# Attention steps issued by whole units, with the maxima products spread along a concave line

## The chip, the cores and the metric

The program runs on one core of a Trainium2 chip. A core has a matrix engine (TensorE, PE in the profile, with its weight loads as PEld), a vector engine (VectorE, DVE), a scalar engine (ScalarE, ACT), GpSimd (POOL) and a queue engine that issues most DMAs (SyncE, SP). Each engine takes its own instructions in order and waits on semaphores that the others raise. The metric is the device time of one execution in microseconds.

## The reference, cut to what matters

```python
x = x + 0.5 * ffn0(layernorm(x))
x = x + attention0(layernorm(x))        # 2048 tokens, 16 heads of 16, causal, ALiBi
x = x + 0.5 * ffn0(layernorm(x))
x = x + 0.5 * ffn1(layernorm(x))
x = x + attention1(layernorm(x))        # the same shape, RoPE and biases
x = x + 0.5 * ffn1(layernorm(x))

attn = softmax(q @ k.T / 4 + alibi + causal)
y = (attn @ v) @ W_o
```

Only the two attentions are touched. In each, every head needs the largest score of each query, the exponentials of the scores less that maximum, their sum, and their product with the values.

## The kernel before, in words

One attention goes through 16 **steps**: four query groups of 512 queries, each for four groups of four heads (`STEPS`). Step `st` works through **units**: a unit is one tile of 128 keys for four heads. Query group `qb` has 4(qb + 1) units a step, so its steps have 4, 8, 12 and 16 units, 160 in all; `first[st]` is a step's first unit. The first four units of a step are on the diagonal: their queries are 512, 384, 256 and 128 wide, and two small mask products (tile `tri`) go ahead of each score product. The others are **full units**, 512 wide. The four steps of query group 1 are steps 4 to 7, those of group 2 are 8 to 11, and those of group 3 are 12 to 15; the last one, the **tail** (units 144 to 159), has a loop of its own.

Three chains run beside each other.

- **Scores.** `scores(un, half)` (L1170) makes the transposed scores of two heads, in two halves of the array at once. Score `i` (four a unit) goes into one of three PSUM banks and waits until ScalarE has finished exponential `i - 3`. `exps` (L1533) writes the probabilities of one head to SBUF.
- **Values.** `values(un, half)` (L1187) multiplies the probabilities by the values, for four heads at once, in eight instructions of 256 queries for each half; it waits until the unit's four exponentials are done. It needs all rows of the array. A unit of at most 256 queries has only one half.
- **Maxima**, for steps to come. `max_products(k)` (L1140) makes the scores of 128 queries against up to 512 keys for two heads, into one of two slots of two PSUM banks each (`open_slot`); VectorE reduces them (L1348), which frees the slot. Every (qb + 1)-th product is on the diagonal, has the mask products (L1137), and is 128 to 512 keys wide. When a step's maxima are complete, VectorE negates them, GpSimd splits them, TensorE turns them (`maxima_rows`, L1197), ScalarE copies them and a DMA writes them into rows of `qt`, which the step's scores then read. When a step's values are complete, ScalarE copies them out (`copy_out`), TensorE turns them (`output`, L1205) and VectorE normalises them; both kinds of turning take a slot too.

The order on each engine is written out by a loop over `p`, two half steps for each unit. `due(p)` says how many maxima products stand ahead of place `p`: a step's maxima spread evenly over the places from `maxima_place(st - 1)` to `maxima_place(st)`, which is four units ahead of the step. Since steps of one group need more products than those of the group before, the count for a unit jumps from 2 to 3 (4 in group 0) where the products of the next group begin. A half step on TensorE is: two scores, the maxima products due, a turning if one is due there, and one half of the values of the unit three half steps back.

Of the kernel before, what the change touches and what calls it, by code (L numbers as in the profile page):

```python
# [35 lines left out]
KD = D // P  # L36
# [7 lines left out]
NG = HEADS // HG  # L44
# [920 lines left out]
def attention_phase(nc, g, name, rope, a, qx, splits, small, loads=()):  # L965
# [8 lines left out]
    with ExitStack() as ctx:  # L974
# [27 lines left out]
        NS = len(STEPS)  # L1002
# [3 lines left out]
            first.append(first[-1] + TPB * (qb + 1))  # L1006
            mbase.append(mbase[-1] + HG // 2 * TPB * (qb + 1))
        UNITS = first[-1]
        LAG, LEAD = 3, 4
        AHEAD = (0, 0, 1, 1, 1, 1, 2, 2)  # L1010
        EARLY = mbase[1] + 2
        TAIL = first[NS - 1]
# [34 lines left out]
        def maxima_place(st):  # L1047

            return max(0, 2 * (first[st] - LEAD))

        def row_place(st):
            return maxima_place(st) + 2

        def out_place(st):

            return 2 * first[st + 1] + LAG + 1

        def due(p):

            for st in range(NS):  # L1060
                end = maxima_place(st)
                if p < end:
                    begin = maxima_place(st - 1)
                    return mbase[st] + -(-(mbase[st + 1] - mbase[st]) * (p - begin) // (end - begin))
            return mbase[NS]

        def max_item(k):

# [28 lines left out]
        def _(e):  # L1097
# [76 lines left out]
            def values(un, half):  # L1174
                st, u = where(un)
                kt, off = key_tile(st, u)
                tiles = first[st + 1] - first[st]
                cols = pv_halves(off)[half]
                if half == 0:
                    e.wait_ge(s.ex, 4 * un + 4)  # L1180
                    if u == 0 and st:
                        e.wait_ge(s.ose, st)
                if cols is None:
                    return
                lo, hi = cols
                for h in range(HG):
                    ins = e.matmul(g.ps[h * VW:h * VW + HD + 1, OB, lo:hi], g.v[:, kt, STEPS[st][1] * HG + h, :],  # L1187
                                   pr[:, un % PB, h, lo:hi], start=u == 0 and half == 0, stop=u == tiles - 1,
                                   skip_group_check=True)
                if hi == BLK:  # L1190
                    ins.then_inc(s.pv, 1)
# [88 lines left out]
            maxima_rows(0)  # L1280
            for k in range(EARLY, due(0)):
                max_products(k)
            for p in range(2 * TAIL):
                scores(p // 2, p % 2)
                for k in range(due(p), due(p + 1)):
                    max_products(k)
                for st in range(1, NS):
                    if p == row_place(st):
                        maxima_rows(st)
                for st in range(NS - 2):  # L1290
                    if p == out_place(st):
                        output(st)
                if p >= LAG:
                    values((p - LAG) // 2, (p - LAG) % 2)
                if p >= 2 * TAIL - KD:
                    turn(0, p - 2 * TAIL + KD)
            for un in range(TAIL, UNITS):
                u = un - TAIL
                b, q = divmod(u, TPB + 1)
                scores(un, 0)  # L1300
                scores(un, 1)
                if 1 <= q and b < NB - 1:
                    project(b, q - 1)
                if q == 0 and 0 < b < NB - 1:
                    turn(b, 1)
                if u:
                    values(un - DELAY, 0)
                values(un - DELAY, 1)
                if q == 2:
                    turn(b + 1, 0)  # L1310
                if u == 3:
                    output_transposes(NS - 2, open_shared("Y14"))
                    released["Y14"] = (s.mx, read)
# [23 lines left out]
        def _(e):  # L1337
# [89 lines left out]
            ring += 1  # L1427
            for k in range(EARLY, due(0)):
                maxima(k)
            for p in range(2 * TAIL):  # L1430
                for k in range(due(p), due(p + 1)):
                    maxima(k)
                for st in range(1, NS):
                    if p == row_place(st):
                        ring += 1
                for st in range(NS - 2):
                    if p == out_place(st):
                        normalise(st, slot_bank(ring))
                        ring += 1
            split_turned(0, 0)  # L1440
            split_turned(0, 1)
            residual(0, 0, shared_bank("O00"))
# [68 lines left out]
        @block.scalar  # L1511
        def _(e):
            kv.scalar(e)
            ring = EARLY - mbase[1]

            def rows(st, bank):

                e.wait_ge(s.ct, st + 1)
                if st:
                    e.wait_ge(s.cdma, 32 * st)  # L1520
                psb = g.ps[:, bank, :].bitcast(BF16)
                e.activation(ctt[:, :], psb[0:MROWS * HG, 0:BLK], ACT.Copy).then_inc(s.ctc, 1)

            def exps(un, half):
                st, u = where(un)
                off = key_tile(st, u)[1]
                for x in range(2):
                    h = 2 * half + x
                    i = 4 * un + h
                    e.wait_ge(s.st, i + 1)  # L1530
                    if h == 0 and un >= PB:
                        e.wait_ge(s.pv, un - PB + 1)
                    e.activation(pr[:, un % PB, h, off:BLK], g.ps[:, score_bank(i), off:BLK], ACT.Exp,  # L1533
                                 scale=HD ** -0.5).then_inc(s.ex, 1)

            def copy_out(st):
                e.wait_ge(s.pv, first[st + 1])
                if st:
                    e.wait_ge(s.ot, st)
                e.activation(osb[:, :], g.ps[:, OB, :], ACT.Copy).then_inc(s.ose, 1)  # L1540

            rows(0, slot_bank(ring))
            ring = due(0) - mbase[1] + 1
            for p in range(2 * TAIL):
                exps(p // 2, p % 2)
                ring += due(p + 1) - due(p)
                for st in range(1, NS):
                    if p == row_place(st):
                        rows(st, slot_bank(ring))
                        ring += 1  # L1550
                for st in range(NS - 2):
                    if p == out_place(st):
                        ring += 1
                    if p == 2 * first[st + 1] + LAG - 1:
                        copy_out(st)
            for un in range(TAIL, UNITS):
                exps(un, 0)
                exps(un, 1)
                if un == TAIL + 1:
                    copy_out(NS - 2)  # L1560
            copy_out(NS - 1)
            e.wait_ge(s.po, 2 * (NB - 1))
            for half in range(2):
                e.wait_ge(s.yt, KD * NB + half)
                e.activation(out_parts(NB - 1, KD - 1)[0][:, HALVES[half]], g.ps[:, shared_bank(f"U{half}"), HALVES[half]],
                             ACT.Copy).then_inc(s.yhi, 1)
# [205 lines left out]
```

## Time and profile before

| What | us |
|---|---|
| median of three executions (1669.83 to 1676.87) | 1671.06 |
| the profiled execution, own time | 1678.49 |
| its span | 1676.7 |
| TensorE busy in the span | 1521.5 (91%) |
| VectorE busy | 1243.0 (74%) |
| ScalarE busy | 945.6 (56%) |
| score exponentials of the first attention begin, end | 237.5, 678.4 |
| those of the second | 1050.3, 1510.0 |

Busy time of TensorE counts pipelined matmuls whose ends are modelled, so a stretch with a busy share near one can still contain time in which the array waits. Where an order is in question, what counts is the distance from one start to the next in the timeline. The stretches below are cut where the first exponential of a step begins. PEclk is the granted TensorE clock, 1.00 for 2.4 GHz and 0.50 for 1.2 GHz.

### The profile page before, as it was taken

The page shows a single profiled execution, that of the slowest core. Times are in us where ns is not written, and L with a number is a line of the kernel's source. Part 1 is how long each engine was busy: PE and PEld are TensorE (multiplying, and loading weights), DVE is VectorE, ACT ScalarE, POOL GpSimd, SP SyncE. Part 2 cuts the span into 40 slices and gives each one's busy share as a digit, 9 for nine tenths or more (in the row PEclk, how much of TensorE's full clock was granted, in tenths as well). Part 3 has the DMA queues.
Part 4 walks back from the last instruction along what each step waited for, and adds up shares of the span by engine and source line. Part 5 has one row for each costly group of instructions (what it writes and reads, how often), then busy time and mean ns, then how long its engine had stood idle before and what let it go on. Part 6 is the DMA issues. An engine that isn't in the chain of part 4 may idle for free. (4 is left out here: it accounts for less than half of the span.)

```text
span 1676.7 us, 32231 instructions
## 1 busy us (share of the span) xinstructions
PE 1521.5 (91%) x13116; PEld 950.9 (57%) x13116; DVE 1243.0 (74%) x1741; ACT 945.6 (56%) x1893; POOL 207.6 (12%) x275
## 2 busy tenths in 40 slices
PE   2798878999999999999899698999999999998997
PEld 0687754444434445688688576544344344456886
DVE  7765457888898883575588886687788988635897
ACT  5454334758768887565344322455577788763442
POOL 0243000000000000166001032000000001120000
PEclk9998968999999999999899897698799999999999
DMA  5000959000000000200100066841110000000000
GB/s 216 26 0 10 182 151 129 26 25 21 19 14 13 2 2 2 76 1 1 38 1 1 15 134 192 101 62 43 30 42 25 13 12 2 2 1 1 13 13 26
DMA packets 38195, 70.58 MB, mean 42 GB/s; under 512 B 5490, under 2 KB 13298, under 8 KB 37236
## 3 DMA queue, kind: packets, MB, share of 16 engines
q1 hardware_dynamic: 38052, 68.58, 18.0%
q8 instruction: 101, 1.65, 0.4%
q14 instruction: 42, 0.34, 0.1%
HBM read 48.90 MB, written 22.15 MB: 42 GB/s over the span
## 5 line engine op out<-in xcount | busy, mean ns | idle before, releaser
L1348 DVE TENSOR_REDUCE l_att_maxima<-psum 128x2 f32<-128x1024 f32 (+3 forms) x640 | 665.3, 1063 | 150.6 <-PE psum L1140 142.2
L1533 ACT ACTIVATE l_att_probs<-psum 128x512 f32<-128x512 f32 (+3 forms) x1280 | 603.8, 533 | 267.1 <-PE psum L1170 246.5
L1187 PE MATMUL psum<-l_att_probs,l_att_v 128*17 128x256 f32 (+2 forms) x4608 | 354.1, 384 | 0.5
L1170 PE MATMUL psum<-l_att_qt,l_kt 51*128 51x512 f32 (+6 forms) x1280 | 321.1, 464 | 6.7 <-ACT l_att_probs L1533 6.7
L1140 PE MATMUL psum<-l_kt,l_att_qt 59*128 59x512 f32 (+7 forms) x1280 | 289.5, 431 | 5.2 <-DVE l_att_maxima L1348 3.4
L1170 PEld LDWEIGHTS psum<-l_att_qt,l_kt 59*128 59x128 f32 (+1 forms) x1280 | 138.7, 193 | 157.7 <-ACT l_att_probs L1533 148.2
L1187 PEld LDWEIGHTS psum<-l_att_probs,l_att_v 128*17 128x17 f32 x4608 | 81.7, 96 | 144.6 <-issue 91.5
L1140 PEld LDWEIGHTS psum<-l_kt,l_att_qt 59*128 59x128 f32 (+1 forms) x1280 | 141.7, 204 | 19.4 <-DVE l_att_maxima L1348 17.7
L358 PE MATMUL psum<-xh,w_ternary 128*128 128x512 f32 x256 | 104.0, 406 | 21.0 <-PEq L165 16.3
L1137 PE MATMUL psum<-tri 64*128 64x128 bf16 x1024 | 90.4, 242 | 22.0 <-DVE l_att_maxima L1348 16.3
L1488 POOL CAST l_att_crow<-l_att_cneg 128x16 bf16<-128x16 f32 x32 | 8.1, 253 | 814.9 <-DVE l_att_cneg L1358 814.9
L358 PE MATMUL psum<-xl,w_ternary 128*128 128x512 f32 x256 | 102.6, 401 | 0.0
L1168 PEld LDWEIGHTS psum<-tri 64*128 64x128 bf16 x1024 | 33.7, 96 | 101.4 <-ACT l_att_probs L1533 63.7
L358 PE MATMUL psum<-xh,l_kt 128*128 128x512 f32 x256 | 84.0, 401 | 3.8 <-DVE xl L156 2.5
L1168 PE MATMUL psum<-tri 64*128 64x128 bf16 x1024 | 83.0, 230 | 3.2 <-DMA l_att_qt<-l_att_ct 3.0
L135 POOL TENSOR_TENSOR rstd<-var,mhalf 128x4 f32<-128x4 f32 x24 | 24.7, 1028 | 416.9 <-DVE var L119 416.7
L1137 PEld LDWEIGHTS psum<-tri 64*128 64x128 bf16 x1024 | 36.1, 103 | 61.6 <-DVE l_att_maxima L1348 34.1
L358 PEld LDWEIGHTS psum<-xh,w_ternary 128*128 128x128 f32 x256 | 49.2, 192 | 33.8 <-issue 18.7
L358 PE MATMUL psum<-xh,wgu_h 128*128 128x512 f32 x128 | 52.7, 412 | 6.5 <-PEq L77 4.0
L358 PEld LDWEIGHTS psum<-xh,l_kt 128*128 128x128 f32 x256 | 48.8, 191 | 16.1 <-issue 4.4
L358 PEld LDWEIGHTS psum<-xl,w_ternary 128*128 128x128 f32 x256 | 49.2, 192 | 10.7
L358 PE MATMUL psum<-xl,wgu_h 128*128 128x512 f32 x128 | 52.1, 407 | 0.0
(209 smaller groups left out, 2477.9 us busy)
## 6 DMA issues: line engine op xcount, KB each, us to landing
l_kt<-qk_scratch SPq DMA_DIRECT2D x48, 256.0 KB, 10.0
qk_scratch<-l_att_kv_parts SPq DMA_DIRECT2D x22, 512.0 KB, 7.9
l_att_qt<-qk_scratch SPq DMA_DIRECT2D x168, 64.0 KB
qk_scratch<-y SPq DMA_DIRECT2D x10, 512.0 KB, 12.9
set_raw<-in_w_gu SPq DMA_DIRECT2D x2, 1024.0 KB, 6.9
y<-in_w_gu SPq DMA_DIRECT2D x1, 2048.0 KB, 7.6
y<-in_rope SPq DMA_DIRECT2D x8, 256.0 KB, 5.8
l_att_w_raw<-in_w_gu SPq DMA_DIRECT2D x4, 512.0 KB
```

What stands on the lines that cost most here:

```text
L135: e.tensor_tensor(g.rstd[:, :], g.var[:, :], g.mhalf[:, :], ALU.pow).then_inc(s.rstd, 1)
L358: ins = e.matmul(g.ps[:, slots[c] + half, :], w_up[w][:, k, col:col + P], xp[x][:, k, :], start=k == 0 and q == 0, stop=k == KD - 1 and q ...
L1137: e.matmul(g.ps[:, bank + x, w - P:w], g.tri[half, (2 + m) * P:(3 + m) * P], g.tri[half, m * P:(m + 1) * P], start=m == 0, stop=False, ski ...
L1140: e.matmul(g.ps[:, bank + x, 0:w], qt[rows_of(x), pair, t * P:(t + 1) * P], g.kt[rows_of(x), pair, c * BLK:c * BLK + w], start=c < qb, sto ...
L1168: e.matmul(g.ps[:, score_bank(i), off:off + P], g.tri[rows, c * P:(c + 1) * P], g.tri[rows, (2 + c) * P:(3 + c) * P], start=c == 0, stop=F ...
L1170: e.matmul(g.ps[:, score_bank(i), off:BLK], g.kt[rows_of(x), hp, kt * P:(kt + 1) * P], qt[rows_of(x), hp, off:BLK], start=u >= TPB, stop=True,
L1187: ins = e.matmul(g.ps[h * VW:h * VW + HD + 1, OB, lo:hi], g.v[:, kt, STEPS[st][1] * HG + h, :], pr[:, un % PB, h, lo:hi], start=u == 0 and ...
L1348: e.tensor_reduce(mp[:, st % 2, 2 * p:2 * p + 2, t, c], g.ps[:, bank:bank + 2, 0:w], AX.X, ALU.max).then_inc(s.mx, 1)
L1488: e.tensor_copy(cr[:, 0], whole).then_inc(s.cp, 1)
L1533: e.activation(pr[:, un % PB, h, off:BLK], g.ps[:, score_bank(i), off:BLK], ACT.Exp, scale=HD ** -0.5).then_inc(s.ex, 1)
```

## The change

The loop runs over whole units up to the tail. TensorE issues two scores, up to two maxima products (`AHEAD_OF_VALUES`), the other two scores, the turnings that are due, both halves of the values of the unit before, and then the maxima products left over. ScalarE makes a unit's four exponentials ahead of a row copy or a copy out, VectorE follows the order of the products. The output of a step is turned one unit sooner. The count of maxima products up to query group 1 is as before; from there `due` is the upper line over the same corner points, so that no unit has more than three. The two turnings of `y` (`turn(0, k)`) and the last half of values move across the border to the tail.

```diff
-        LAG, LEAD = 3, 4
+        LEAD = 4
+        AHEAD_OF_VALUES = 2
...
-        def row_place(st):
-            return maxima_place(st) + 2
-
-        def out_place(st):
-
-            return 2 * first[st + 1] + LAG + 1
+        def row_unit(st):
+
+            return maxima_place(st) // 2 + 1
+
+        def out_unit(st):
+
+            return first[st + 1] + 1
+
+        corners = [(maxima_place(st), mbase[st + 1]) for st in range(NS)]
...
-            for st in range(NS):
-                end = maxima_place(st)
-                if p < end:
-                    begin = maxima_place(st - 1)
-                    return mbase[st] + -(-(mbase[st + 1] - mbase[st]) * (p - begin) // (end - begin))
-            return mbase[NS]
+            for (a, c), (b, d) in zip(corners[:NG - 1], corners[1:NG]):
+                if p < b:
+                    return c + -(-(d - c) * max(0, p - a) // (b - a))
+            late = corners[NG - 1:]
+            return max([-(-((d - c) * (p - a) + c * (b - a)) // (b - a)) for a, c in late for b, d in late if a <= p < b],
+                       default=mbase[NS])
+
+        def due_in(un):
+
+            items = range(due(2 * un), due(2 * un + 2))
+            return items[:AHEAD_OF_VALUES], items[AHEAD_OF_VALUES:]
...
-            for p in range(2 * TAIL):
-                scores(p // 2, p % 2)
-                for k in range(due(p), due(p + 1)):
+            for un in range(TAIL):
+                before_values, after_values = due_in(un)
+                scores(un, 0)
+                for k in before_values:
                     max_products(k)
+                scores(un, 1)
                 for st in range(1, NS):
-                    if p == row_place(st):
+                    if un == row_unit(st):
                         maxima_rows(st)
                 for st in range(NS - 2):
-                    if p == out_place(st):
+                    if un == out_unit(st):
                         output(st)
-                if p >= LAG:
-                    values((p - LAG) // 2, (p - LAG) % 2)
-                if p >= 2 * TAIL - KD:
-                    turn(0, p - 2 * TAIL + KD)
+                if un:
+                    values(un - 1, 0)
+                    values(un - 1, 1)
+                for k in after_values:
+                    max_products(k)
+            for k in range(KD):
+                turn(0, k)
             for un in range(TAIL, UNITS):
...
                 if u:
                     values(un - DELAY, 0)
-                values(un - DELAY, 1)
+                    values(un - DELAY, 1)
...
+                exps(un, 0)
+                exps(un, 1)
+                ring += len(before_values)
```

What TensorE issues in two full units of a step of query group 3 (step 13, units 6 and 7), before the change: scores read `l_att_qt,l_kt`, maxima products `l_kt,l_att_qt`, values `l_att_probs,l_att_v`; `tri` is a mask.

```order
L1170 MATMUL psum<-l_att_qt,l_kt 128x512 x2
L1140 MATMUL psum<-l_kt,l_att_qt 128x512 x2
L1187 MATMUL psum<-l_att_probs,l_att_v 17x256 x4
L1170 MATMUL psum<-l_att_qt,l_kt 128x512 x2
L1140 MATMUL psum<-l_kt,l_att_qt 128x512 x2
L1187 MATMUL psum<-l_att_probs,l_att_v 17x256 x4
```

And in the changed kernel, for the same two units, where the second has a diagonal product:

```order
L1179 MATMUL psum<-l_att_qt,l_kt 128x512 x2
L1149 MATMUL psum<-l_kt,l_att_qt 128x512 x4
L1179 MATMUL psum<-l_att_qt,l_kt 128x512 x2
L1196 MATMUL psum<-l_att_probs,l_att_v 17x256 x8
L1179 MATMUL psum<-l_att_qt,l_kt 128x512 x2
L1149 MATMUL psum<-l_kt,l_att_qt 128x512 x2
L1146 MATMUL psum<-tri 128x128 x4
L1149 MATMUL psum<-l_kt,l_att_qt 128x256 x2
L1179 MATMUL psum<-l_att_qt,l_kt 128x512 x2
L1196 MATMUL psum<-l_att_probs,l_att_v 17x256 x8
```

The first half of the values no longer stands between a unit's two pairs of scores; both maxima products stand there instead.

A full unit of query group 1 (step 6, unit 6) on TensorE, before, with three maxima products, two of them in a row:

```order
L1170 MATMUL psum<-l_att_qt,l_kt 128x512 x2
L1140 MATMUL psum<-l_kt,l_att_qt 128x512 x4
L1187 MATMUL psum<-l_att_probs,l_att_v 17x256 x4
L1170 MATMUL psum<-l_att_qt,l_kt 128x512 x2
L1137 MATMUL psum<-tri 128x128 x4
L1140 MATMUL psum<-l_kt,l_att_qt 128x384 x2
L1187 MATMUL psum<-l_att_probs,l_att_v 17x256 x4
```

The same unit and the first score of the next in the changed kernel:

```order
L1179 MATMUL psum<-l_att_qt,l_kt 128x512 x2
L1146 MATMUL psum<-tri 128x128 x4
L1149 MATMUL psum<-l_kt,l_att_qt 128x512 x4
L1179 MATMUL psum<-l_att_qt,l_kt 128x512 x2
L1196 MATMUL psum<-l_att_probs,l_att_v 17x256 x8
L1179 MATMUL psum<-l_att_qt,l_kt 128x512 x2
```

It has two products now, since the line has moved some to earlier steps of the group, each of which carries 18 instead of 16.

A full unit of query group 2 that has a third product (step 10, unit 8) in the changed kernel, with the start of the unit behind it:

```order
L1179 MATMUL psum<-l_att_qt,l_kt 128x512 x2
L1149 MATMUL psum<-l_kt,l_att_qt 128x512 x2
L1146 MATMUL psum<-tri 128x128 x4
L1149 MATMUL psum<-l_kt,l_att_qt 128x256 x2
L1179 MATMUL psum<-l_att_qt,l_kt 128x512 x2
L1196 MATMUL psum<-l_att_probs,l_att_v 17x256 x8
L1149 MATMUL psum<-l_kt,l_att_qt 128x512 x2
L1179 MATMUL psum<-l_att_qt,l_kt 128x512 x2
L1149 MATMUL psum<-l_kt,l_att_qt 128x512 x4
```

The third stands behind the values, and only one pair of scores lies between it and the next two.

## Rows read from the trace of the kernel before

**Rows 1.** the first line of the profile page.

```profile
span 1676.7 us, 32231 instructions
```

**Rows 2.** busy time by stretch: groups 1 to 3, group 1 of attention two.

```profile
core 0: us, PE busy (x) PEld busy (x) DVE busy (x) ACT busy (x) POOL busy (x), PEclk, DMA share, GB/s
294.40:385.80 91.40, 85.41 (x991) 39.87 (x988) 76.60 (x85) 62.12 (x136) 4.04 (x16) 0.98 0.08 24
385.80:515.70 129.90, 124.49 (x1396) 53.73 (x1390) 114.30 (x117) 97.13 (x201) 4.04 (x16) 1.00 0.06 18
515.70:637.10 121.40, 119.45 (x1310) 49.85 (x1308) 101.83 (x100) 98.14 (x198) 3.02 (x12) 1.00 0.02 6
1110.40:1213.50 103.10, 97.81 (x990) 43.90 (x988) 76.87 (x85) 62.42 (x137) 4.02 (x16) 0.83 0.12 34
```

**Rows 3.** the same view, steps 5 and 11 of attention one.

```profile
315.20:336.20 21.00, 20.31 (x250) 9.58 (x248) 16.95 (x20) 15.43 (x35) 1.00 (x4) 1.00 0.09 25
480.90:515.70 34.80, 32.60 (x355) 13.79 (x352) 31.92 (x33) 24.40 (x51) 1.01 (x4) 1.00 0.05 16
```

**Rows 4.** timeline, a full unit of step 12 (start, duration, engine, ...).

```profile
540.23 0.50 PE L1170 MATMUL psum<-l_att_qt,l_kt 59*128 59x512 f32 x2
...
540.56 0.40 PE L1140 MATMUL psum<-l_kt,l_att_qt 59*128 59x512 f32 x2
...
540.76 2.31 ACT L1533 ACTIVATE l_att_probs<-psum 128x512 f32<-128x512 f32 x4 [0.26 <-PE psum L1170]
...
540.89 0.63 PE L1187 MATMUL psum<-l_att_probs,l_att_v 128*17 128x256 f32 x8
...
541.03 2.45 DVE L1348 TENSOR_REDUCE l_att_maxima<-psum 128x2 f32<-128x1024 f32 x2 [0.26 <-PE psum L1140]
...
542.67 0.50 PE L1170 MATMUL psum<-l_att_qt,l_kt 59*128 59x512 f32 x2
```

**Rows 5.** timeline, unit 4 of step 13, no values between its scores.

```profile
566.26 0.50 PE L1170 MATMUL psum<-l_att_qt,l_kt 59*128 59x512 f32 x2
...
566.60 0.40 PE L1140 MATMUL psum<-l_kt,l_att_qt 59*128 59x512 f32 x2
...
566.80 2.06 ACT L1533 ACTIVATE l_att_probs<-psum 128x512 f32<-128x512 f32 x4 [0.97 <-PE psum L1170]
...
566.84 0.39 PE L1170 MATMUL psum<-l_att_qt,l_kt 59*128 59x512 f32 x1
...
567.45 0.49 PE L1170 MATMUL psum<-l_att_qt,l_kt 59*128 59x512 f32 x1 [0.22 <-ACT l_att_probs L1533]
```

**Rows 6.** timeline, unit 12 of step 14, in which no maxima product is left.

```profile
626.45 0.50 PE L1170 MATMUL psum<-l_att_qt,l_kt 59*128 59x512 f32 x2
...
628.06 0.63 PE L1187 MATMUL psum<-l_att_probs,l_att_v 128*17 128x256 f32 x8
...
628.62 0.50 PE L1170 MATMUL psum<-l_att_qt,l_kt 59*128 59x512 f32 x2
```

**Rows 7.** timeline, a whole unit of value products in the tail.

```profile
643.21 1.06 PE L1187 MATMUL psum<-l_att_probs,l_att_v 128*17 128x256 f32 x16
...
644.19 0.66 PE L1228 MATMUL psum<-consts,y 128*128 128x128 f32 x4
```

**Rows 8.** timeline of VectorE, reductions that run back to back in step 11.

```profile
482.55 6.88 DVE L1348 TENSOR_REDUCE l_att_maxima<-psum 128x2 f32<-128x1024 f32 x6 [0.22 <-PE psum L1140]
```

**Rows 9.** busy time by stretch, first five units of step 13.

```profile
555.69:568.45 12.76, 12.54 (x161) 5.82 (x157) 11.60 (x13) 8.55 (x22) 0.00 (x0) 1.00 0.00 1
```

**Rows 10.** timeline, the turning of an output in step 13.

```profile
561.59 0.65 PE L1205 MATMUL psum<-consts,l_att_o 128*128 128x128 f32 x4
562.17 0.41 PE L1187 MATMUL psum<-l_att_probs,l_att_v 128*17 128x256 f32 x4
```

**Rows 11.** groups by form, exponentials of attention one, widest and narrowest of four.

```profile
L1533 ACT ACTIVATE l_att_probs<-psum 128x512 f32<-128x512 f32 x447 | 238.6, 597 | 69.5 <-PE psum L1170 59.1
...
L1533 ACT ACTIVATE l_att_probs<-psum 128x128 f32<-128x128 f32 x64 | 14.2, 275 | 19.5 <-PE psum L1170 19.5
```

More of the change, by code:

```diff
@@ L1429, in _ @@
                 maxima(k)
-            for p in range(2 * TAIL):
-                for k in range(due(p), due(p + 1)):
+            for un in range(TAIL):
+                before_values, after_values = due_in(un)
+                for k in before_values:
                     maxima(k)
                 for st in range(1, NS):
-                    if p == row_place(st):
+                    if un == row_unit(st):
                         ring += 1
                 for st in range(NS - 2):
-                    if p == out_place(st):
+                    if un == out_unit(st):
                         normalise(st, slot_bank(ring))
                         ring += 1
+                for k in after_values:
+                    maxima(k)
             split_turned(0, 0)
@@ L1543, in _ @@
             ring = due(0) - mbase[1] + 1
-            for p in range(2 * TAIL):
-                exps(p // 2, p % 2)
-                ring += due(p + 1) - due(p)
+            for un in range(TAIL):
+                before_values, after_values = due_in(un)
+                exps(un, 0)
+                exps(un, 1)
+                ring += len(before_values)
                 for st in range(1, NS):
-                    if p == row_place(st):
+                    if un == row_unit(st):
                         rows(st, slot_bank(ring))
@@ L1551, in _ @@
                 for st in range(NS - 2):
-                    if p == out_place(st):
+                    if un == out_unit(st):
                         ring += 1
-                    if p == 2 * first[st + 1] + LAG - 1:
+                    if un == first[st + 1]:
                         copy_out(st)
+                ring += len(after_values)
             for un in range(TAIL, UNITS):
```

## The prediction

> **What bounds the kernel now.** I read the page first: 1676.7 us of span [rows 1], 1678.5 for the profiled execution. The two attentions' unit loops hold some 900 us of it, and nothing outside them changes. Then I cut the first attention's loop by query group and asked for busy time [rows 2]. Groups 1, 2 and 3 (steps 4 to 14) take 91.4, 129.9 and 121.4 us, and TensorE is busy for 85.4, 124.5 and 119.5 of them. So TensorE seems to be the bound, most of all in group 3 (98%). But VectorE is not far behind (114.3 of 129.9 in group 2), and within a group the steps differ: step 5, with two maxima products a unit, takes 21.0 us; step 11, where there are three in many units, is held by VectorE, 31.9 busy of 34.8, with TensorE at 32.6 [rows 3]. That unevenness is what the line is to remove.
>
> The timeline says what busy time hides. A full unit with two wide products takes 2.44 us from score to score (540.23 to 542.67) [rows 4]: twice scores, product, values, at 0.33, 0.33 and 0.56. In that order the second pair of scores comes 1.22 after the first. Its second member needs the first exponential, which starts 0.53 after the scores (540.23 to 540.76) and takes 0.6. Where the values between the pairs are missing, the reader sees that wait alone: scores at 566.26, product at 566.60, third score at 566.84, and the fourth only at 567.45, released by the exponential [rows 5]. So a unit's fourth score cannot start sooner than 1.19 after its first. Before, 1.22 hides this by 0.03.
>
> **The full unit after the change.** The order is scores, two products, scores, sixteen value products. Without waits it is 0.33 to the first product, 0.24 to the second and 0.24 to the third score (566.60 to 566.84 has such a step between score and product that use the array alike; I take it for product after product too, from 0.2 to 0.33), and then the scores, and the values. But three steps end at 0.81, and the fourth score starts at 1.19: 0.38 of waiting in every full unit, and the values are queued behind it in order. What follows can be read where no product is left: from the first score to the values behind the fourth is 1.61 (626.45 to 628.06) [rows 6]. Sixteen value products take 0.98 to the next operation (643.21 to 644.19) [rows 7], against two times 0.56 before; joining the halves gains 0.14. The full unit is 1.61 + 0.98 = 2.59, whether its products are wide or on the diagonal, since either fits into the 0.38. Before it was 2.44 with wide products and somewhat more with a diagonal one. That is a loss of 0.1 to 0.15 on each full unit that was not held by VectorE.
>
> VectorE can add to this. With both products side by side, a unit's second one needs the slot of the second reduction of the unit before. From a first product that is 0.47 (540.56 to 541.03), one reduction behind another, the second's own 1.22, and about 0.05 to start again. Six reductions back to back take 6.88 [rows 8], so one follows another at (6.88 - 1.22) / 5 = 1.13. The sum is 2.87, and the next second product comes a unit and 0.24 later: a unit under 2.63 waits. Full units just meet it.
>
> **The narrow units.** The first five units of a step have narrower scores or values; in step 13 they take 12.76 together [rows 9]. After the change each is the same chain: score to fourth score, score to values 0.42 with the mask products (0.1) and less for fewer queries, then the values by their width. The turning of an output adds 0.58 (561.59 to 562.17) [rows 10] to unit 1. The exponential takes 0.60 at 512 queries and 0.28 at 128 [rows 11], two widths lie between. This gives 1.25 + 0.52 + 0.98 = 2.75; 1.10 + 0.46 + 0.58 + 0.98 = 3.12; 0.93 + 0.40 + 0.78 = 2.11; 0.77 + 0.34 + 0.55 = 1.66; and 1.19 + 0.42 + 0.34 = 1.95. Together 11.6, a gain of 1.2. But the last three are 0.5, 1.0 and 0.7 short of the 2.63 that VectorE wants. Diagonal reductions are shorter, so I charge half of these 2.2 us: 1.1, between 0 and 2.2. The gain is then nothing.
>
> **The sum, for one attention.**
> - Group 3, steps 12 to 14. A step is 11.6 + 1.1 + 11 x 2.59 + 0.3 for turning the maxima rows = 41.5, against 121.4 / 3 = 40.5. In step 14 the last four units have no products; they ran at 2.17 (626.45 to 628.62) and go to 2.59, some 1.3 more. The last half of the values (0.56) leaves for the tail's side and comes back there in a joined form. Together +3.5.
> - Group 2, steps 8 to 11. 11.6 + 1.1 + 7 x 2.59 + 0.3 = 31.1. The line gives each step 25 or 26 products in 12 units, so two units have a third behind the values: 0.3 each, and since three reductions take 3.4 in a unit of 2.9, the next unit waits some 0.5. That makes 32.7 a step, 130.8 in all against 129.9: +0.9. Steps 8 and 9 pay what 10 and 11 gain.
> - Group 1, steps 4 to 7. Half of the reductions are diagonal, so I take 0.7 in place of 1.1: 11.6 + 0.7 + 3 x 2.59 + 0.3 + two third products at 0.3 and 0.35 of waiting = 21.7. Four are 86.8, less 0.6 since step 4 begins with a narrow unit's values: 86.2, against 91.4. That is -5.
> - Group 0. The counts are the same up to step 2, the steps wait for the keys' DMA, and step 3 has one product more. I take 0, from -2 to +2.
>
> So one attention is at -0.6, within 5 either way: what the line brings in group 1 the order of the full units takes back in group 3. The copies of ScalarE come after a unit's four exponentials instead of between them; they fit into what ScalarE idles, 0.9 a unit (24.4 busy of 34.8 in the 12 units of step 11), so they cost nothing; uncovered, two of 0.6 in each of 15 steps would cost 36 us. The row DMA leaves about 1 us later of the three units that it has.
>
> The second attention has the same order, but in group 1 it takes 103.1 at a granted clock of 0.83, where the first takes 91.4 at 0.98 [rows 2]. Of these 11.7 us between none and all go with the change. Part of this time lies in the stretches where VectorE holds TensorE, which the line removes, but the clock also falls in step 5, which has none: I take 3. Against its own 1678.5 the changed execution is then 1678.5 - 1.2 - 3 = 1674.3. The median of the runs lies 7.4 below the profiled one: 1667 for the median, -0.2%.
>
> **Rivals.**
> - *The clock comes back* (faster). If the whole 11.7 goes and not 3, the time is 1667 - 9 = 1658. For it: less waiting for VectorE where the clock fell. Against: the first attention waits in the same places and kept 0.98.
> - *The wait for the exponential is not seen* (faster). Then a full unit is 0.33 + 0.24 + 0.24 + 0.42 + 0.98 = 2.21, and the 73 that come behind a full unit in each attention gain 0.38 each: 55 us, 1612. The Trainium skill, "TensorE: Matmul & The Clock Gate", section "Part 2: What happens when you issue a matmul", speaks against it: only weight loads are pulled ahead and matmuls stay in program order, so the values cannot pass the waiting score. The row at 567.45 has the wait with work queued behind it.
> - *The slots hold every unit* (slower). Two products side by side need 2.63. If the fit of 2.59 + 0.24 to 2.87 fails, as it does behind a third product, the wait of one unit is handed on: 0.3 on each of 73 full units in two attentions, +44; from 0.06 a unit on it is a loss that can be measured. With half of them: 1689. For it: step 11 now, where VectorE is 92% busy and TensorE waits. Against: VectorE needs some 2.1 a unit on average, and the next narrow reduction gives the wait back.
> - *The clock falls in the steps with waits* (slower). Each full unit now has 0.38 of idle TensorE. If the second attention's groups 2 and 3, 251 us by the first's rows, lost what its group 1 loses now (11.7 on 91.4), that is 32; half of it gives 1683. The same page of the Trainium skill, section "A second HAM failure mode: psum-queue depth-cycling", says that short idles between groups of matmuls, when frequent, can make the clock swing between its two levels. Against: step 14's last units have such waits and group 3 ran at 1.00 [rows 2].
>
> **How the numbers follow.** A measurement of this kernel tells about 0.5%, 8.4 us, from no change. My forecast, 1660 to 1677, has 0.50; the clock that comes back 0.25; the unseen wait 0.04; the slots 0.12; the falling clock 0.09. A small part of the forecast lies beyond 8.4 on the fast side and part of the clock's case within it, so faster 0.32, same 0.50, slower 0.18. The range leaves out the unseen wait and the outer parts of the others: 1652 to 1685.
>
> **What would show it.** In the profile after, a full unit of step 12 at 2.59, with the fourth score 1.19 behind the first and idle time ended by the exponentials; sixteen value products 0.98 apart; steps 4 to 7 near 21.5 each and all alike; steps 8 to 11 near 33; steps 12 and 13 at 41 to 42. A full unit of 2.4 or less, or waits of products for reductions in most full units, would prove me wrong.

## The result and the profile after

The changed kernel is slower: 1700.09 us (1697.12 to 1703.44) against 1670.88 (1669.83 to 1676.87), a ratio of 1.0145, between 1.0114 and 1.0176. The experiments ran on two chips, where the kernel before had medians of 1673.9 to 1679.5; on one of them the changed kernel, run again, came to 1.0154 (1.0108 to 1.0199). The forecast was 1667, in a range of 1652 to 1685.

The first line of the page after, which answers to [rows 1]:

```profile
span 1701.7 us, 32231 instructions
```

The instructions are as many as before, and the span is 25.0 longer. Busy time by stretch after: groups 0 to 3 of attention one (group 3 without the tail), group 1 of attention two, then steps 5 and 11 of attention one; [rows 2, 3] have the same stretches before:

```profile
core 0: us, PE busy (x) PEld busy (x) DVE busy (x) ACT busy (x) POOL busy (x), PEclk, DMA share, GB/s
239.00:303.70 64.70, 56.25 (x604) 32.47 (x600) 39.76 (x52) 27.92 (x72) 4.01 (x16) 0.74 0.75 99
303.70:397.10 93.40, 83.47 (x998) 44.98 (x996) 74.96 (x85) 62.40 (x137) 4.02 (x16) 0.96 0.09 24
397.10:531.70 134.60, 124.66 (x1388) 64.16 (x1386) 111.55 (x115) 94.85 (x200) 4.03 (x16) 0.99 0.06 17
531.70:659.50 127.80, 121.54 (x1311) 60.12 (x1308) 98.08 (x99) 95.76 (x198) 3.02 (x12) 1.00 0.02 5
1137.30:1231.50 94.20, 85.17 (x998) 45.54 (x996) 74.89 (x85) 62.26 (x137) 4.01 (x16) 0.95 0.13 38
325.80:348.40 22.60, 20.50 (x262) 11.05 (x260) 18.07 (x21) 15.53 (x35) 1.00 (x4) 1.00 0.08 24
498.90:531.70 32.80, 30.75 (x346) 15.68 (x342) 27.18 (x28) 23.69 (x50) 1.01 (x4) 1.00 0.06 17
```

Group 0 before, which was not shown:

```profile
237.50:294.40 56.90, 49.66 (x598) 27.58 (x594) 39.56 (x51) 27.40 (x71) 4.01 (x16) 0.85 0.86 113
```

All groups of the first attention lose: 7.8, 2.0, 4.7 and 6.4, together 20.9. The second loses 3.4 in all (460.6 to 464.0): its group 1 falls from 103.1 to 94.2 as its clock rises from 0.83 to 0.95, and the other groups lose 12.1. In groups 2 and 3 of the first attention TensorE's busy time grows by only 0.2 and 2.1 us and in group 1 it falls, so the loss there is waiting. Not so in its group 0: there busy time grows by 6.6 of the 7.8, from 49.66 to 56.25, while the granted clock falls from 0.85 to 0.74. The line evens the steps as it should: step 11 falls from 34.8 to 32.8, and steps 8 and 9 rise.

The timeline of a full unit of step 12 after (start, duration, engine, line, operation), for [rows 4]:

```profile
557.24 0.50 PE L1179 MATMUL psum<-l_att_qt,l_kt 59*128 59x512 f32 x2
...
557.58 0.63 PE L1149 MATMUL psum<-l_kt,l_att_qt 59*128 59x512 f32 x4
...
558.05 0.88 PE L1179 MATMUL psum<-l_att_qt,l_kt 59*128 59x512 f32 x2
558.42 0.18 PEld L1179 LDWEIGHTS psum<-l_att_qt,l_kt 59*128 59x128 f32 x1 [0.42 <-ACT l_att_probs L1550]
...
558.85 1.06 PE L1196 MATMUL psum<-l_att_probs,l_att_v 128*17 128x256 f32 x16
559.84 0.19 PEld L1179 LDWEIGHTS psum<-l_att_qt,l_kt 59*128 59x128 f32 x2 [0.42 <-ACT l_att_probs L1550]
```

This is the forecast unit: the fourth score 1.18 behind the first, held by an exponential, values at 1.61, the next unit at 2.60. What was not forecast stands in the units with a turning. Unit 1 of step 12, with the output's turning (L1214):

```profile
534.69 2.09 DVE L1362 TENSOR_REDUCE l_att_maxima<-psum 128x2 f32<-128x1024 f32 x2 [0.34 <-PE psum L1149]
...
535.14 0.42 PE L1179 MATMUL psum<-l_att_qt,l_kt 59*128 59x384 f32 x1
...
535.98 0.66 PE L1214 MATMUL psum<-consts,l_att_o 128*128 128x128 f32 x4 [0.42 <-DVE l_att_maxima L1362]
...
536.56 1.06 PE L1196 MATMUL psum<-l_att_probs,l_att_v 128*17 128x256 f32 x16
...
538.31 2.36 DVE L1362 TENSOR_REDUCE l_att_maxima<-psum 128x2 f32<-128x1024 f32 x2 [0.91 <-PE psum L1149]
```

The scores are done at 535.56, and the turning starts at 535.98, when VectorE has ended the first of the two reductions (it began at 534.69 and takes 1.22, to 535.91). The turning takes the next of the two slots; both products of the unit are ahead of it, so the next slot is that of the first product. The sixteen value products (the trace shows two for each of the eight in the order lists) need no slot, but stand behind it. Then VectorE, once it has normalised the output, has nothing until the next unit's products: 0.91 idle. The unit with the rows' turning (L1206), 12 units later, does the same:

```profile
565.83 1.56 DVE L1362 TENSOR_REDUCE l_att_maxima<-psum 128x2 f32<-128x1024 f32 x2 [0.24 <-PE psum L1149]
...
567.21 0.33 PE L1206 MATMUL psum<-identb,l_att_crow 128*12 128x128 bf16 x3 [0.50 <-DVE l_att_maxima L1362]
...
567.42 1.03 PE L1196 MATMUL psum<-l_att_probs,l_att_v 128*17 128x256 f32 x13
...
568.38 0.50 PE L1179 MATMUL psum<-l_att_qt,l_kt 59*128 59x512 f32 x2
...
569.18 2.36 DVE L1362 TENSOR_REDUCE l_att_maxima<-psum 128x2 f32<-128x1024 f32 x2 [1.79 <-PE psum L1149]
```

What TensorE waited for ahead of the turnings of the rows and of the output, over both attentions (us in total, times, longest), before and then after:

```profile
PE psum L1197 <- DVE l_att_maxima L1348: 9.9, 18, 1.1
PE psum L1205 <- DVE l_att_maxima L1348: 4.6, 6, 0.9
```

```profile
PE psum L1206 <- DVE l_att_maxima L1362: 8.6, 17, 0.9
PE psum L1214 <- DVE l_att_maxima L1362: 10.6, 28, 0.7
```

The output's turning waits in 28 of 30 places in place of 6. The rows' turning waited as long before; in the trace before, unit 13 of step 12, which has it, takes 3.01 between neighbours of 2.44.

### The profile page after: what moved, and what is told of

It is laid out like the page before. It is cut to its first block and busy times, and to the rows that moved or that the text cites. A ratio compares the mean times of both kernels' runs of the same rounds, so it can differ in the third digit from the quotient of the medians.

```text
span 1701.7 us, 32231 instructions
## 1 busy us (share of the span) xinstructions
PE 1512.7 (89%) x13116; PEld 1004.0 (59%) x13116; DVE 1228.8 (72%) x1741; ACT 937.2 (55%) x1893; POOL 207.6 (12%) x275
## 5 line engine op out<-in xcount | busy, mean ns | idle before, releaser
L1362 DVE TENSOR_REDUCE l_att_maxima<-psum 128x2 f32<-128x1024 f32 (+3 forms) x640 | 650.2, 1061 | 178.5 <-PE psum L1149 176.3
L1550 ACT ACTIVATE l_att_probs<-psum 128x512 f32<-128x512 f32 (+3 forms) x1280 | 593.2, 536 | 305.1 <-PE psum L1179 300.8
L1179 PE MATMUL psum<-l_att_qt,l_kt 51*128 51x512 f32 (+6 forms) x1280 | 346.9, 446 | 3.6 <-ACT l_att_probs L1550 3.6
L1196 PE MATMUL psum<-l_att_probs,l_att_v 128*17 128x256 f32 (+2 forms) x4608 | 310.7, 382 | 0.0
L1149 PE MATMUL psum<-l_kt,l_att_qt 59*128 59x512 f32 (+7 forms) x1280 | 269.5, 438 | 20.5 <-DVE l_att_maxima L1362 18.9
L1179 PEld LDWEIGHTS psum<-l_att_qt,l_kt 59*128 59x128 f32 (+1 forms) x1280 | 164.7, 194 | 116.7 <-ACT l_att_probs L1550 100.6
L1196 PEld LDWEIGHTS psum<-l_att_probs,l_att_v 128*17 128x17 f32 x4608 | 111.4, 98 | 107.0 <-ACT l_att_probs L1550 33.6
L1149 PEld LDWEIGHTS psum<-l_kt,l_att_qt 59*128 59x128 f32 (+1 forms) x1280 | 132.4, 203 | 57.2 <-DVE l_att_maxima L1362 48.3
```

Of the source, the lines that this page charges most:

```text
L1149: e.matmul(g.ps[:, bank + x, 0:w], qt[rows_of(x), pair, t * P:(t + 1) * P], g.kt[rows_of(x), pair, c * BLK:c * BLK + w], start=c < qb, sto ...
L1179: e.matmul(g.ps[:, score_bank(i), off:BLK], g.kt[rows_of(x), hp, kt * P:(kt + 1) * P], qt[rows_of(x), hp, off:BLK], start=u >= TPB, stop=True,
L1362: e.tensor_reduce(mp[:, st % 2, 2 * p:2 * p + 2, t, c], g.ps[:, bank:bank + 2, 0:w], AX.X, ALU.max).then_inc(s.mx, 1)
```

## The experiments

Ratios are to the kernel before on the same chip, with their 95% intervals. Lengths of units and steps are read between first exponentials.

**The line alone.** The order of half steps with the new `corners` and `due`.

```diff
+        corners = [(maxima_place(st), mbase[st + 1]) for st in range(NS)]
-            for st in range(NS):
-                end = maxima_place(st)
...
+            for (a, c), (b, d) in zip(corners[:NG - 1], corners[1:NG]):
...
```

> The old order of half steps, with the new line of maxima products. Theory (the order costs, the line gains): groups 1 and 2 get evener and faster than before, 91.4 to 86-89 and 129.9 to 126-129 us in the first attention, group 0 and 3 within 1 us; the time is 1655 to 1667. Rival (the line itself costs, since its products come earlier): group 1 or 2 grows, 1675 or more.

Measured: 1669.14 us, ratio 0.994 (0.9906 to 0.9974). The line by itself makes the kernel faster, though 1669.14 lies just above the 1655 to 1667 expected, on a chip where the kernel before is 8.6 slower. Steps 8 and 11 of attention one:

```profile
389.50:422.10 32.60, 30.86 (x354) 13.24 (x352) 28.62 (x29) 24.19 (x50) 1.01 (x4) 1.00 0.06 16
...
487.30:518.60 31.30, 30.36 (x344) 12.97 (x340) 27.97 (x29) 24.16 (x50) 1.01 (x4) 1.00 0.07 18
```

Step 11 gains 3.5, step 8 pays 1.7, and group 2 as a whole goes from 129.9 to 129.1. Group 1, expected at 86 to 89, took 95.2 at a granted clock of 0.91 in the first attention, and 93.5 at 0.94 in the second, where it was 103.1 at 0.83 before: one profile does not tell here what the line does.

**The order alone.** The changed kernel with the even spread of before in `due`.

```diff
-            for (a, c), (b, d) in zip(corners[:NG - 1], corners[1:NG]):
...
+            for st in range(NS):
+                end = maxima_place(st)
...
```

> Whole units, with the old spread of the maxima products. Theory: all of the loss is in the order, and the line's gain in steps 6, 7, 10 and 11 is missing: as slow as the changed kernel or slower, 1700 to 1712; full units with two products still at 2.59. Rival (the line costs): back near 1671 to 1680.

Measured: 1700.7 us, ratio 1.0108 (1.0041 to 1.0175). The loss lies in the order of whole units, not in the line. Nor is a gain of the line shown in this order: group 2 of attention one takes 133.0 without it, with step 11 at 37.3, and 134.6 with it.

**Turnings behind the values.** On TensorE both turnings go behind the unit's values.

```diff
+                if un:
+                    values(un - 1, 0)
+                    values(un - 1, 1)
                 for st in range(1, NS):
                     if un == row_unit(st):
                         maxima_rows(st)
...
-                if un:
-                    values(un - 1, 0)
-                    values(un - 1, 1)
```

> The changed kernel with both kinds of turning behind the sixteen value products instead of ahead of them; nothing else moves, and VectorE and ScalarE keep their order. Theory (a turning waits for the slot of the unit's first product, and the values wait behind it): units with a turning of the maxima rows go from 3.35-5.4 to about 2.9-3.2, unit 1 of a step from 3.55 to about 3.1, unit 1 in group 0 from 4.3-7.9 to about 4; some 12 to 20 us less in each attention, 1662 to 1676. Rival (the fourth score's wait in every full unit is the whole loss): 1693 to 1700.

Measured: 1684.83 us, ratio 1.0021 (0.9993 to 1.0049): 1.2 of the 1.45% come back, 11.6 us in the first attention and 8.9 in the second, a little less than the 12 to 20 expected. The output's turning now starts without a wait, and then the next unit:

```profile
524.50 1.06 PE L1196 MATMUL psum<-l_att_probs,l_att_v 128*17 128x256 f32 x16
525.49 0.66 PE L1214 MATMUL psum<-consts,l_att_o 128*128 128x128 f32 x4
526.08 0.29 PE L1177 MATMUL psum<-tri 64*128 64x128 bf16 x4
```

Over both attentions, TensorE has no wait for VectorE ahead of either turning.

Unit 1 of step 12 takes 3.06 and the rows' unit 2.87; the forecast had 3.12 and 2.89. Groups 2 and 3 take 130.6 and 125.7, within 0.8 of the forecast. Group 0 hardly moves (63.1 and 66.2). There the rows, turned later, also leave later; TensorE's longest wait for their DMA in attention one was 3.0 before; in the changed kernel and then in this one it is:

```profile
PE psum L1177 <- DMA l_att_qt<-l_att_ct: 3.6, 1, 3.6
```

```profile
PE psum L1177 <- DMA l_att_qt<-l_att_ct: 6.5, 1, 6.5
```

**Short exponentials.** The changed kernel; in full units ahead of the tail the exponentials cover 128 of the 512 queries.

```diff
-                    e.activation(pr[:, un % PB, h, off:BLK], g.ps[:, score_bank(i), off:BLK], ACT.Exp,
+                    end = off + P if TAIL > un >= PB and u >= TPB else BLK
+                    e.activation(pr[:, un % PB, h, off:end], g.ps[:, score_bank(i), off:end], ACT.Exp,
```

> The changed kernel with the exponentials of full units ahead of the tail cut to 128 of 512 queries (the other probabilities keep what stood there), so that one takes 0.28 instead of 0.60 and the score's wait ends 0.32 sooner. Theory (this wait sets the full unit): 2.59 goes to about 2.27 wherever no turning stands, 146 units by 0.32 = 47 less, 1645 to 1665, less where VectorE then becomes the bound. Rival (the unit is set by TensorE's own products): full units stay at 2.5 to 2.6, 1695 to 1702.

Measured: 1681.18 us, ratio 1.0011 (0.9976 to 1.0046). A full unit with wide products:

```profile
543.24 0.50 PE L1179 MATMUL psum<-l_att_qt,l_kt 59*128 59x512 f32 x2
...
544.04 0.55 PE L1179 MATMUL psum<-l_att_qt,l_kt 59*128 59x512 f32 x2
...
544.52 1.06 PE L1196 MATMUL psum<-l_att_probs,l_att_v 128*17 128x256 f32 x16
545.51 0.50 PE L1179 MATMUL psum<-l_att_qt,l_kt 59*128 59x512 f32 x2
```

It takes 2.27, with no wait in the profile's rows; groups 2 and 3 lose 5.2 and 5.5. So the exponential's length does set the full unit with wide products. But the time missed the 1645 to 1665 expected. Units with a diagonal product, half of the full units in group 3, stay at 2.54 to 2.66: there the second product waits for its slot, so the slots would be the next bound, close behind the exponential.

**Half of the values put back.** The changed kernel with the first half of the values between the two pairs of scores.

```diff
+                if un:
+                    values(un - 1, 0)
                 scores(un, 1)
...
                 if un:
-                    values(un - 1, 0)
                     values(un - 1, 1)
```

> Takes the changed kernel and puts only the first half of the values back between a unit's two pairs of scores; products stay side by side, turnings stay ahead of the second half. Theory (full units lost because the joined values no longer cover the wait of the fourth score): three steps of TensorE, 0.33 + 0.24 + 0.24, and 0.56 of values end at 1.37, behind the 1.19 at which the fourth score can start, so a full unit falls from 2.59 to 2.44; groups 2 and 3 lose about 4 and 5 us per attention, and turnings have 0.56 less of waiting ahead of half of the values; the ratio to the kernel before falls from 1.0145 to about 1.000. Rival (two products side by side hold the unit by VectorE's slots, at 2.6 or more, whatever covers the score): full units stay at 2.55 to 2.65 and the ratio at 1.010 or more.

Measured: 1730.89 us, ratio 1.0322 (1.0287 to 1.0356). The theory's number failed, and this is the slowest kernel but one. A full unit of step 12:

```profile
564.56 0.69 PE L1179 MATMUL psum<-l_att_qt,l_kt 59*128 59x512 f32 x2
...
564.90 0.82 PE L1149 MATMUL psum<-l_kt,l_att_qt 59*128 59x512 f32 x4
...
565.65 0.63 PE L1196 MATMUL psum<-l_att_probs,l_att_v 128*17 128x256 f32 x8
...
566.21 0.50 PE L1179 MATMUL psum<-l_att_qt,l_kt 59*128 59x512 f32 x2
566.63 0.63 PE L1196 MATMUL psum<-l_att_probs,l_att_v 128*17 128x256 f32 x8
...
567.19 0.69 PE L1179 MATMUL psum<-l_att_qt,l_kt 59*128 59x512 f32 x2
```

It is 1.09 + 0.56 + 0.42 + 0.56 = 2.63. I had taken 0.81 from scores to values over two products; it is 1.09. Of the 0.28 between them, 0.20 is the wait for an exponential again, in another place. The row of two scores at 564.56 is 0.69 long, because the second score starts only at 564.76, 0.05 after the third exponential of the unit before has ended:

```profile
564.11 0.60 ACT L1551 ACTIVATE l_att_probs<-psum 128x512 f32<-128x512 f32 x1 [0.69 <-PE psum L1179]
```

```profile
564.76 0.49 PE L1179 MATMUL psum<-l_att_qt,l_kt 59*128 59x512 f32 x1
```

No list of waits has it, since the other half of the array works meanwhile; then the values, which need all rows, wait for the later half. A unit's third score and the second of the next unit are three scores apart, like the first and the fourth, and so need the same 1.18 (563.58 to 564.76). With one half of the values between the pairs, the next pair comes 0.98 after the third score (566.21 to 567.19), and 0.20 are missing. The same distance, 0.05 after that exponential, stands in ten of the eleven full units of step 12. So this edit covers one wait and opens the other; the order before, with 1.22 from pair to pair, covers both [rows 4].

The other 0.08 is the step from the last product to the values, 0.32 or 0.33 and not 0.24. The values begin 0.07 before the modelled end of the product ahead of them (565.65 against 565.72 here, 540.89 against 540.96 in [rows 4]), a product 0.17 before that of the scores (540.56 against 540.73). "TensorEngine Tiling (Array Packing)" of the Trainium skill, section "Tiling Modes", says that a change of the tiling mode drains the array; the rows agree, since scores and products use halves of the array and the values all of it.

The rival's figure came true, though not by slots: in this unit no row waits for VectorE. A part of the time is the clock's: in the second attention steps 12 and 13 took 94.8 at a granted clock of 0.89, in the first 87.0 at 1.00.

**The same with late turnings.** That edit and the turnings behind the second half; the cut is against the kernel of late turnings.

```diff
+                if un:
+                    values(un - 1, 0)
                 scores(un, 1)
                 if un:
-                    values(un - 1, 0)
                     values(un - 1, 1)
                 for st in range(1, NS):
...
```

> The kernel of the turnings behind the values, with the first half of the values back between the two pairs of scores. Both causes removed and nothing left out. If they are two and add: full unit 2.44, unit 1 of a step 2.9, unit with the rows' turning 2.7; groups 1 to 3 together 9 us per attention under the kernel with late turnings alone; only group 0 stays some 6 us per attention above the kernel before; ratio 0.990, between 0.985 and 0.996. If the paired products hold VectorE's slots, the ratio stays near 1.002.

Measured: 1733.14 us, ratio 1.0339 (1.0289 to 1.0388); full units 2.63 to 2.82. The two gains do not add as expected, since the half put back opens a wait of its own.

**The output's turning one unit later.** Late turnings, and:

```diff
-            return first[st + 1] + 1
+            return first[st + 1] + 2
```

> The kernel of the turnings behind the values, with the turning of an output one unit later (unit 2 of the next step, as before the change), so that in group 0, whose steps have four units, it no longer falls into the unit of the rows' turning. Theory (group 0 loses because both turnings meet in unit 1 and the second takes the slot of the second product): group 0 falls from 63 and 66 to 57 to 60 us, ratio from 1.002 to about 0.996. Rival (group 0 loses by the row DMA or the keys leaving later): group 0 stays at 63 and 66, ratio 1.000 to 1.004.

Measured: 1682.18 us, ratio 1.0053 (1.0026 to 1.0081); group 0 at 65.6 and 65.8. The theory on group 0 fell: the two turnings in one unit are not what holds it.

**Products apart.** Late turnings, and a unit's second product behind its second scores.

```diff
-                for k in before_values:
+                for k in before_values[:1]:
                     max_products(k)
                 scores(un, 1)
+                for k in before_values[1:]:
+                    max_products(k)
```

> The kernel of the turnings behind the values, with a unit's second product put behind its second scores: values still joined, products no longer side by side. Theory (the joined values leave nothing ahead of the fourth score but the products, and a product beside another is what fills the wait): the second product now stands behind the wait, so a full unit grows from 2.59 by one product, 0.24 to 0.33, to 2.83 to 2.92; with 73 such units in each attention that is 35 to 48 us, ratio 1.022 to 1.030. Rival (the side-by-side products hold the unit by VectorE's slots, and the fourth score's wait is only their shadow): apart, the full unit falls to 2.45 to 2.55 and the ratio to 0.990 or less.

Measured: 1714.58 us, ratio 1.0239 (1.0195 to 1.0284). A full unit, whose fourth score now shows its wait:

```profile
547.45 0.50 PE L1179 MATMUL psum<-l_att_qt,l_kt 59*128 59x512 f32 x2
...
548.64 0.50 PE L1179 MATMUL psum<-l_att_qt,l_kt 59*128 59x512 f32 x1 [0.21 <-ACT l_att_probs L1552]
548.64 0.73 PE L1149 MATMUL psum<-l_kt,l_att_qt 59*128 59x512 f32 x2
...
549.30 1.06 PE L1196 MATMUL psum<-l_att_probs,l_att_v 128*17 128x256 f32 x16
...
550.29 0.51 PE L1179 MATMUL psum<-l_att_qt,l_kt 59*128 59x512 f32 x2
```

2.84, with the fourth score 1.19 behind the first. The wait for the exponential is the full unit's bound, and the second product beside the first is what used the time.

**Late turnings in the order before**, with the line (two runs) and without it.

```diff
+                if p >= LAG:
+                    values((p - LAG) // 2, (p - LAG) % 2)
                 for st in range(1, NS):
                     if p == row_place(st):
...
-                if p >= LAG:
-                    values((p - LAG) // 2, (p - LAG) % 2)
```

> The order before (half steps) with the concave line, and the two turnings behind the half's values in place of ahead of them. If a turning also waited for a slot with values queued behind it in the order before: 0.2 to 0.4 less at some 27 places in each attention, ratio from 0.994 with the line alone to 0.985 to 0.990. If the half step's single product left the slot free in time, the ratio stays at 0.992 to 0.997. Over 1.000 if the rows, turned 0.56 later, come late for their DMA.

> The kernel before with one edit: the two turnings behind the half's values in place of ahead of them; no line, half steps. If the gain of 0.8% of the line with late turnings came from the turnings: ratio 0.988 to 0.996, groups 1 and 0 shorter by 2 to 4 us. If it came from the line alone: ratio 0.997 to 1.003, steps 10 and 11 still at 33 and 35.

> The half-step order with the line and the late turnings once more, in five rounds, beside the changed kernel on one chip. Expected: 0.9915 again, between 0.988 and 0.995, faster than the kernel before and than the line alone (0.994).

Measured: with the line 1661.22 us, ratio 0.9915 (0.9887 to 0.9942), and again 1660.16 us, 0.9928 (0.9898 to 0.9957): the fastest version here, faster than both kernels. Without it 1666.64 us, 0.9972 (0.9939 to 1.0005), by itself not told from no change. The 0.985 to 0.990 expected did not come, and the intervals overlap that of the line alone (0.9906 to 0.9974), so a gain of the late turnings in this order is not shown. Steps 12 and 13 are at 40.5 or 40.6 in all of them, as before.

**The changed kernel again.**

> The changed kernel once more, on the chip of the experiments, where the kernel before has a median of 1675 to 1680 in place of 1671. If the loss is the order's and not the chip's: ratio 1.011 to 1.018, so 1695 to 1708 us.

Measured: 1698.32 us, ratio 1.0154 (1.0108 to 1.0199). The loss is not the chip's.

## Why the prediction was wrong

In the first attention, by group (us against before):

| Group | forecast | changed kernel | late turnings |
|---|---|---|---|
| 0 | 0 | +7.8 | +6.2 |
| 1 | -5.2 | +2.0 | -1.9 |
| 2 | +0.9 | +4.7 | +0.7 |
| 3, steps 12 to 14 | +3.5 | +6.4 | +4.3 |

- **Right: the full unit.** 2.59 forecast, 2.60 measured, by the mechanism forecast: with wide products, short exponentials take it to 2.27, a product moved behind the wait to 2.84. The narrow units, 11.6 with 1.1 of waits, came to 13.0 in step 13, of which unit 1 is the excess. In the sum for group 3 the last four units of step 14 are counted twice, since 11 x 2.59 holds them already: 1.3 too much. That group 3 with late turnings still comes within 0.8 is in part luck, for the sum leaves out the two turnings of `y`, with which the last unit of step 14 takes 3.70 (in step 12 it takes 2.67).
- **Wrong, the step that failed: the turnings.** I charged them at their own duration, "The turning of an output adds 0.58" and "0.3 for turning the maxima rows". Unit 1 of step 13 took 3.55 in place of 3.12, and the rows' unit 3.35 in place of 2.59 + 0.3: 0.43 and 0.46, together 0.89 of the 0.93 that the step is above 41.5. A turning takes a slot, and I asked only when a product finds one. I had the rival that slots hold the unit, but placed it on the full units, where the exponential's wait hides it; it came where something else than a product takes a slot, with the values behind it. The trace before could have told it: there too the rows' turning waited for a slot in 18 places, and its unit took 3.01. Moved behind the values, the turnings cost what I had charged, and groups 2 and 3 fall to the forecast.
- **Wrong: group 0.** I took 0, from -2 to +2, since the counts hardly change and "the steps wait for the keys' DMA". It lost 7.8 and 5.3. Whole units have 61.0 to 68.5 in every run, half steps 55.9 to 61.2. In the second attention, before and then after, the clock is the same and so is, nearly, TensorE's busy time:

```profile
1050.30:1110.40 60.10, 56.51 (x598) 31.42 (x594) 39.54 (x51) 27.62 (x71) 4.01 (x16) 0.72 0.82 104
```

```profile
1071.90:1137.30 65.40, 56.96 (x604) 32.81 (x600) 39.98 (x52) 27.91 (x72) 3.99 (x16) 0.72 0.79 95
```

So there the loss is waiting, 4.2 of the 5.3 in one wait for the rows' DMA, which TensorE does not have in that group before:

```profile
PE psum L1177 <- DMA l_att_qt<-l_att_ct: 4.2, 1, 4.2
```

In the first attention that wait grows only from 3.0 to 3.6 (to 6.5 with late turnings, which thus pay a part of what they gain), and most of the loss is busy time at a lower clock: step 3 took 15.5 at 0.67 where it took 10.8 at 1.00 before, and 11.7 at 1.00 with products apart. Why the clock falls there stays open.

- **Partly wrong: group 1.** With late turnings, steps 4 to 7 take 21.7, 22.0, 22.4 and 23.3 against 21.7 forecast, so the gain of the line and the narrow units was there, at 1.9 of 5.2. In the changed kernel the turnings take it back.
- **The second attention's clock.** I took 3 of 11.7; 8.9 went. The rival that the clock comes back was nearer, and could not show against the loss. But the clock of this stretch is not the order's alone: the kernels of half steps have 92.8 to 103.1 here, so that none of the 8.9 is shown to come from the change. Group 1 of attention two in the two runs of the fastest version, which are one kernel:

```profile
1102.00:1194.80 92.80, 88.26 (x990) 40.10 (x986) 76.14 (x85) 62.33 (x137) 4.02 (x16) 0.94 0.12 38
```

```profile
1101.30:1200.40 99.10, 94.78 (x990) 42.04 (x986) 76.18 (x85) 62.46 (x136) 4.04 (x16) 0.86 0.12 36
```

- **The falling clock** did not come where I had placed it: group 3 has a wait in every full unit and a granted clock of 1.00. It came in group 0 of the first attention, which I had at nothing.

By the table, which rests on one profiled execution of each kernel, the turnings hold about 11.6 of the 20.9 in the first attention, and group 0 most of the rest.

## What to carry to other kernels

When work is put together in a queue, ask of each instruction that takes a buffer from a ring which one it takes now, who must free it, and what stands behind it that needs none: an instruction of 0.3 us cost 0.76 here because sixteen products waited behind it. Put such instructions last, behind the work that needs no slot. And where two engines feed each other, count the steps that lie between a result and its use in the new order; a joined block of 0.98 in place of two of 0.56 saved 0.14 and uncovered a wait of 0.32 (2.59 to 2.27 without it).

## What the runs showed of the hardware

- The same kernel has one stretch at 92.8 us with a granted clock of 0.94, and at 99.1 with 0.86, in two executions. A difference of some us in one stretch of one profile is no evidence on the change.
- Where two halves of the array work at once, one half can wait and no list of waits shows it: the second of two scores started 0.20 late (564.76 against 564.56), and the values behind them came 0.20 later. The sign of it is the length of the row, 0.69 for two scores in place of 0.50.
- From a product on half of the array to values on all rows it was 0.33 (540.56 to 540.89 in [rows 4]), from a product to a score on half of the array 0.24 (566.60 to 566.84 in [rows 5]).
